# Causal attention with keys on partitions: scores made twice, the row maximum in two extra contraction rows, no transposes of the probabilities

### What is the reference?

```python
h = layernorm(x, gamma1, beta1)
Q, K, V = (heads(h @ W + b) for W, b in ((Wq, bq), (Wk, bk), (Wv, bv)))   # each [B, 16, 512, 32]
scores = jnp.einsum('bhqd,bhkd->bhqk', Q, K) / np.sqrt(32)
scores = jnp.where(causal, scores, -jnp.inf)
attn = jax.nn.softmax(scores, axis=-1)
ctx = jnp.einsum('bhqk,bhkd->bhqd', attn, V).transpose(0, 2, 1, 3).reshape(B, T, C)
x1 = x + ctx @ Wo + bo
h2 = layernorm(x1, gamma2, beta2)
x2 = x1 + gelu(h2 @ W1 + b1) @ W2 + b2          # W1 512 x 2048
return x + gate_score[:, None, None] * (x2 - x)
```

### What was edited?

The scores of a group are made twice. The first pass is as before, and its only reader is the maximum on VectorE; 12 more of the 44 groups of this pass are placed in the first feed-forward layer. When all maxima of a query tile are there, GpSimd scales them by -1/32768 and splits them in two f16 columns, TensorE transposes these to 32 rows, VectorE copies them, and two DMAs put them in rows 96 and 97 of the stacked queries; the same rows of the stacked keys hold 32768. The second pass has keys on partitions and contracts 98 rows, so it yields the scores less the maximum, already transposed. ScalarE takes the exponential of a whole group at once with a constant bias, GpSimd's affine select zeroes what the mask forbids in the block on the diagonal, and the split into high and low reads this tile in SBUF and not a PSUM bank. A column of ones beside each head's values gives the sums of the softmax, and the context is read out in three parts of 6, 6 and 4 heads on two banks, where it was two of 8. The quotas of fillers and the steps of the side jobs are set anew; the output projection's split context lies in a slice of the h2 tiles.

```diff
-QUOTA = [16, 3, 3, 3, 3, 3, 3, 3, 4, 4, 3] + [6] * 10 + [5, 5] + [4] * 10 + [5, 5] + [4] * 3 + [5] * 6 + [6] * 3
+QUOTA = [5] * 8 + [4, 4, 4, 5] * 4 + [5] * 4 + [5, 5, 5, 6] * 4 + [5, 5, 6]
...
+PART_HEADS = [(0, 6), (6, 12), (12, 16)]
+GUARD_ROW, GUARD_SCALE = PARTS * DH, 32768.0
+FEED_USES = [("S", g) for g in range(7)] + [("G", 0)] + [("S", g) for g in range(7, 12)]
+STEP_USES = {0: [("S", 12), ("G", 1), ("S", 13)], 9: [("G", 2), ("S", 29)], 25: [("G", 3)]}
...
+            def guard_rows(i, qt):
+                sp.wait_ge(maxed, NU * i + USES.index(("G", qt)) + 1)
+                for part in range(2):
+                    row = GUARD_ROW + part
+                    sp.dma_start(stacks[row:row + 1, 0, :, :, qt * P:(qt + 1) * P].rearrange("r j d t -> r (j d) t"),
+                                 max_rows[NH * part:NH * (part + 1), :]).then_inc(guarded, 16)
...
-            def negate(i, g):
...
+            def split_max(i, qt):
...
+                pool.tensor_scalar(max_cols[:, 0], row, -1.0 / GUARD_SCALE, None, ALU.mult).then_inc(max_high, 1)
...
+            def select(i, g):
...
+                pool.wait_ge(exp_done, NG * i + g + 1)
+                pool.affine_select(out=own, in_=own, compare_op=ALU.is_ge, fill=0.0, base=0,
+                                   pattern=[[0, heads], [1, P]], channel_multiplier=-1).then_inc(selected, 1)
...
             def probs_high(i, g):
-                act.wait_ge(p_filled, NG * i + g + 1)
-                act.activation(pt_hi[:, g % 3, 0:width], trans_ps[g % 2][:, 0:width], ACT.Copy).then_inc(p_high, 1)
+                act.wait_ge(selected, NG * i + g + 1)
...
+                act.activation(pt_hi[:, g % 3, 0:width], probs[:, g % 3, 0:width], ACT.Copy).then_inc(p_high, 1)
...
             def exps(i, g, first):
-                for a in range(heads):
-                    e = act.activation(probs[:, g % 2, a * width:(a + 1) * width],
-                                       score_ps[g % 2][:, a * width:(a + 1) * width], ACT.Exp,
-                                       bias=nmax[:, g % 2, a:a + 1], scale=exp_scale[:],
-                                       accum_out=sums[:, qt % 2, h0 + a:h0 + a + 1])
...
+                act.activation(probs[:, g % 3, 0:width], trans_ps[g % 2][:, 0:width], ACT.Exp, bias=log_p,
+                               scale=exp_scale).then_inc(exp_done, 1)
...
-            def probs_turn(i, g, first):
...
-                turn(trans_ps[g % 2], [probs[:, g % 2, b * P:(b + 1) * P]
-                                       for b in range(GROUPS[g][2] * (GROUPS[g][0] + 1))], p_filled)
+            def scores_t(i, g, first):
...
+                if g == FIRST[qt]:
+                    pe.wait_ge(guarded, 16 * GUARD_DMAS * (TT * i + qt + 1))
...
+                        last = pe.matmul(trans_ps[g % 2][:, b * P:(b + 1) * P],
+                                         stacks[0:GUARD_ROW + 2, 1, j, dt, kt * P:(kt + 1) * P],
+                                         stacks[0:GUARD_ROW + 2, 0, j, dt, qt * P:(qt + 1) * P],
+                                         start=True, stop=True, skip_group_check=True)
...
+                if kind == "G":
+                    pe.wait_ge(max_split, TT * i + g + 1)
+                    pe.matmul(ps[0:2 * NH, 0:P], max_cols[:].rearrange("p s h -> p (s h)"), ident_h[:], start=True,
+                              stop=True, skip_group_check=True).then_inc(scored, 1)
...
-                        pe.matmul(ps[:, h % HALF], pt_hi[:, g % 3, b], v_all[:, kt, h],
...
+                        pe.matmul(ps[:, h], pt_hi[:, g % 3, b], v_all[:, kt, h0 + a], start=(h == 0 and kt == 0),
+                                  stop=False, skip_group_check=True)
+                        last = pe.matmul(ps[:, h, 0:DH + 2], pt_lo[:, g % 3, b], v_all[:, kt, h0 + a, 0:DH + 2],
...
-                    if s + 1 < NG:
-                        scores(i, s + 1, first)
-                    if 1 <= s <= NG:
-                        probs_turn(i, s - 1, first)
+                    for _ in STEP_USES.get(s, ()):
+                        score_use(i, u, first)
+                        u += 1
+                    if s < NG:
+                        scores_t(i, s, first)
```

More of the change, by code:

```diff
@@ L38 @@
 MASKED = -1e30
-COLS, LATE, CONSTS = 2, 9, 9
+COLS, LATE, CONSTS = 2, 9, 14
 GROUPS = [(qt, h0, max(1, TT // (qt + 1) if qt < 2 else 1))
@@ L47 @@
 LAST = [max(g for g, x in enumerate(GROUPS) if x[0] == qt) for qt in range(TT)]
[L48 to L53, removed]
+PART_HEADS = [(0, 6), (6, 12), (12, 16)]
+VP = len(PART_HEADS)
+VW = 2 * DH + 2
+PART_OF = {h: part for part, (a, b) in enumerate(PART_HEADS) for h in range(a, b)}
+PART_LAST = {(qt, part): max(g for g, x in enumerate(GROUPS) if x[0] == qt and x[1] < PART_HEADS[part][1])
+             for qt in range(TT) for part in range(VP)}
+GUARD_ROW, GUARD_SCALE = PARTS * DH, 32768.0
+FEED_USES = [("S", g) for g in range(7)] + [("G", 0)] + [("S", g) for g in range(7, 12)]
+FEED_FROM = FJ - len(FEED_USES)
+STEP_USES = {0: [("S", 12), ("G", 1), ("S", 13)], 9: [("G", 2), ("S", 29)], 25: [("G", 3)]}
+STEP_USES.update({s: [("S", 12 + 2 * s), ("S", 13 + 2 * s)] for s in range(1, 8)})
+STEP_USES.update({s: [("S", 20 + s)] for s in range(8, 24) if s != 9})
+USES = FEED_USES + [u for s in sorted(STEP_USES) for u in STEP_USES[s]]
+NU = len(USES)
+assert sorted(USES) == sorted([("S", g) for g in range(NG)] + [("G", qt) for qt in range(TT)])
+GUARD_AT = {s: u[1] for s, us in STEP_USES.items() for u in us if u[0] == "G"}
 STEPS = NG + 3
@@ L64 @@
 F_MMS, W_MMS = 3 * FJ, 3 * DK
-QUOTA = [16, 3, 3, 3, 3, 3, 3, 3, 4, 4, 3] + [6] * 10 + [5, 5] + [4] * 10 + [5, 5] + [4] * 3 + [5] * 6 + [6] * 3
+QUOTA = [5] * 8 + [4, 4, 4, 5] * 4 + [5] * 4 + [5, 5, 5, 6] * 4 + [5, 5, 6]
 assert sum(QUOTA) == TT * F_MMS + (TT - 1) * W_MMS and len(QUOTA) == STEPS
-CTX_EVAC = {6: (0, 0), 8: (0, 1), 14: (1, 0), 16: (1, 1), 25: (2, 0), 32: (2, 1), 45: (3, 0), STEPS: (3, 1)}
-assert all(s >= min(HALF_LAST[part] + 5, STEPS) for s, part in CTX_EVAC.items())
-W_AT = {LAST[0] + 8: 0, LAST[1] + 10: 1, LAST[2] + 8: 2}
+CTX_EVAC = {5: (0, 0), 6: (0, 1), 8: (0, 2), 11: (1, 0), 14: (1, 1), 16: (1, 2), 22: (2, 0), 28: (2, 1), 32: (2, 2),
+            38: (3, 0), 44: (3, 1), STEPS: (3, 2)}
+assert all(s >= PART_LAST[part] + 4 for s, part in CTX_EVAC.items())
+CTX_AT = {0: 9, 1: 17, 2: 33}
+W_AT = {11: 0, 24: 1, 37: 2}
 FILLERS = []
@@ L257, in hidden_bank, with value_part @@
             return trans_ps[1] if j == FJ - 1 else dense_ps[j % 2]
+        def value_part(i, qt, part):
+            n, (a, b) = VP * (TT * i + qt) + part, PART_HEADS[part]
+            return n, slice(a, b), value_ps[n % 2][:, 0:VW * (b - a)].rearrange("p (h m) -> p h m", m=VW)
         block = ctx.enter_context(nc.Block())
         STACK_DMAS = 2 * PARTS * HPT
+        GUARD_DMAS = 2
         QKV = 3 * DK
@@ L287, in store_out, with rows_out, steps @@
                 sp.dma_start(out_rows[f, t], out_sb[:]).then_inc(stored, 16)
+            def guard_rows(i, qt):
[4 more added lines that the diff above has]
+                                 max_rows[NH * part:NH * (part + 1), :]).then_inc(guarded, 16)
+            def rows_out(i, t):
+                store_out(i - 1, t)
+                sp.dma_start(base[:, t], x_rows[i, t]).then_inc(res_in[t % 2], 16)
+            def steps(i, nxt, first=False):
+                guard_rows(i, 0)
+                for s in range(STEPS):
+                    if s in GUARD_AT:
+                        guard_rows(i, GUARD_AT[s])
+                    if s in F_EVAC and not first:
+                        rows_out(i, F_EVAC[s])
+                    for job in SIDE[s]:
+                        if job in (("z", 0), ("z", 1)):
+                            load_x(i, nxt, job[1] + 2)
+                    if first and s in W2_LOAD:
+                        half = W2_LOAD[s]
+                        sp.wait_ge(biased, 3)
+                        sp.wait_ge(low_split, SPLITS + DK // 2 * (2 - half))
+                        rows = slice(FJ // 2 * half, FJ // 2 * (half + 1))
+                        sp.dma_start(w2_stage[:, rows], w2_rows[:, rows]).then_inc(w2_in[half], 16)
             def iteration(i, nxt):
@@ L292, in iteration @@
                 load_x(i, nxt, 1)
[L293 to L298, removed]
+                steps(i, nxt)
+                rows_out(i, TT - 1)
             for tile, v in ((bet1, beta1), (gam1, gamma1)):
@@ L313, in _ @@
             sp.dma_start(w1_stage[:, 0:DK // 2], w1_rows[:, 0:DK // 2]).then_inc(w1_in[0], 16)
[L314 to L320, removed]
+            steps(0, 1, True)
             for i in range(1, B - 1):
@@ L347, in inverse_std @@
                 pool.wait_ge(row_stats, n)
-                pool.tensor_tensor(veps[:, which:which + 1], mv[:, which, 1:2], c_eps[:],
+                pool.tensor_tensor(veps[:, which:which + 1], mv[:, which, 1:2], c_eps,
                                    ALU.add).then_inc(row_veps, 1)
```

(76 more changed lines are left out.)

218 lines of the change are left out of this document (113 added, 105 removed).

### What did one profiled run look like?

The page is one execution under the profiler, slowest core; times in us unless marked ns, Lnnn a source line. Parts: engine busy times, 40 slices in busy tenths (PEclk is TensorE's granted clock), DMA queues, the critical chain, the costliest instruction groups (busy, mean ns, idle before and its releaser), DMA issues.

```text
span 2895.4 us, 51029 instructions
## 1 busy us (share of the span) xinstructions
PE 2799.1 (97%) x19966; PEld 1605.9 (55%) x19966; DVE 1850.7 (64%) x3506; ACT 1579.6 (55%) x3619; POOL 542.0 (19%) x1816
## 2 busy tenths in 40 slices
PE   7779999999999999999999999999999999999989
PEld 5554655556465564646556465555646556464644
DVE  3684847658485674847668485775848567484762
ACT  3773736556274654737456383655727455473741
POOL 0220312203031120302113031120303112030220
PEclk9879999999999999999999999999999999999999
DMA  4302020110202011020200202011020201102000
GB/s 132 96 29 52 30 59 23 41 26 30 59 23 66 12 40 39 30 59 23 64 14 27 52 30 59 17 43 30 31 59 23 66 12 33 45 31 59 23 16 15
DMA packets 57214, 117.10 MB, mean 40 GB/s; under 512 B 15248, under 2 KB 15248, under 8 KB 56464
## 3 DMA queue, kind: packets, MB, share of 16 engines
q1 hardware_dynamic: 51296, 112.24, 14.2%
q10 hardware_dynamic: 5680, 1.60, 0.3%
HBM read 46.69 MB, written 16.78 MB: 22 GB/s over the span
## 4 chain that ended last, share of the span: by engine, by line
PE 87%; ACT 6%; DVE 5%; issue 1%; ACTq 1%; POOL 0%; POOLq 0%; DVEq 0%
PE dense L661 22%; PE dense L675 19%; PE dense L634 17%; PE trans L580 9%; PE dense L688 4%; PE score L708 4%; ACT probs L469 4%; PE value L730 3%; PE dense L580 2%; DVE rmax L935 1%; PE trans L661 1%; PE trans L688 1%; PE score L713 1%; DVE pt_lo L855 1%; PE value L733 1%
## 5 line engine op out<-in xcount | busy, mean ns | idle before, releaser
L469 ACT ACTIVATE probs<-score,nmax,exp_scale 128x512 f32<-128x512 f32 (+3 forms) x1024 | 630.9, 628 | 164.0 <-POOL nmax L371 161.7
L675 PE MATMUL dense<-w_hi,g_all 128*128 128x512 f16 x2048 | 669.0, 379 | 2.5 <-DVE out_sb L966 2.5
L935 DVE TENSOR_REDUCE rmax<-score 128x1 f32<-128x384 f32 (+3 forms) x704 | 448.6, 637 | 192.2 <-PE score L713 182.4
L368 POOL TENSOR_TENSOR umax<-log_p,rmax 128x1 f32<-128x1 f32 (+2 forms) x704 | 138.4, 197 | 1714.4 <-DVE rmax L935 1714.3
L855 DVE TENSOR_TENSOR pt_lo<-trans,pt_hi 128x512 f16<-128x512 f32 (+1 forms) x704 | 444.7, 632 | 6.5 <-ACT pt_hi L423 6.5
L423 ACT ACTIVATE pt_hi<-trans 128x512 f16<-128x512 f32 (+1 forms) x704 | 398.3, 566 | 89.3 <-PE trans L580 80.1
L580 PE MATMUL trans<-ident,probs 128*128 128x128 f32 x2560 | 409.0, 279 | 29.2 <-DVE pt_lo L855 25.8
L457 ACT ACTIVATE probs<-dense,b,inv_s 128x512 f32<-128x512 f32 x240 | 186.7, 778 | 427.7 <-PE dense L661 427.7
L675 PE MATMUL dense<-w_lo,g_all 128*128 128x512 f16 x1024 | 388.5, 379 | 0.0
L661 PE MATMUL dense<-h_hi,w_hi 128*128 128x512 f16 x960 | 365.2, 380 | 1.4 <-DVE h_lo L844 1.4
L661 PE MATMUL dense<-h_hi,w_lo 128*128 128x512 f16 x960 | 365.1, 380 | 0.0
(11 more groups left out here) (172 smaller groups left out, 4492.9 us busy)
## 6 DMA issues: line engine op xcount, KB each, us to landing
stacks<-g_all SPq DMA_DIRECT2D x384, 128.0 KB, 2.4
xn<-in_x SPq DMA_DIRECT2D x64, 256.0 KB, 3.0
out<-out_sb SPq DMA_DIRECT2D x64, 256.0 KB, 2.0
base<-in_x SPq DMA_DIRECT2D x60, 256.0 KB, 2.9
g_all<-in_L_cond_W SPq DMA_DIRECT2D x4, 2048.0 KB, 8.4
base<-in_x ACTq DMA_DIRECT2D x2, 512.0 KB, 5.5
stacks<-in_L_cond_Wq SPq DMA_DIRECT2D x1, 1024.0 KB, 8.3
stacks<-in_L_cond_Wk SPq DMA_DIRECT2D x1, 1024.0 KB, 10.8
```

The source lines that it names most:

```text
L469: e = act.activation(probs[:, g % 2, a * width:(a + 1) * width], score_ps[g % 2][:, a * width:(a + 1) * width], ACT.Exp, bias=nmax[:, g % ...
L675: mm = pe.matmul(ff_ps[:], gsrc[:, j, t * P:(t + 1) * P], wsrc[:, j], start=(n == 0), stop=(n == F_MMS - 1))
L935: dve.tensor_reduce(rmax[:, g % 2, 0:heads], ps, AX_X, ALU.max).then_inc(maxed, 1)
```

### What were the times without the change?

| what | value |
| --- | --- |
| median of three runs | 2902.91 us (2897.2 to 2915.19) |
| the profiled execution | 2897.22 us, span 2895.4 us |
| TensorE busy, share of the span | 2799.1 us, 97% |
| VectorE busy | 1850.7 us, 64% |
| ScalarE busy | 1579.6 us, 55% |
| GpSimd busy | 542.0 us, 19% |
| chain that ended last, by engine | PE 87%, ACT 6%, DVE 5%, issue 1% |
| chain, line of the transposes (L580) | PE trans 9%, PE dense 2% |
| GpSimd addition of 128x512 f32 | mean 1267 ns |
| GpSimd affine select of 128x128 f32 (constants) | 292 ns |
| mean granted clock of TensorE | 0.988 of full |

### Faster or slower?

The kernel now needs 1.5% more time.

The changed kernel takes 2946.16 us (median of 4 runs, 2943.96 to 2950.43) against 2901.97 us for the kernel before on the same chip: ratio 1.015, 95% interval 1.0126 to 1.0174. The forecast of 2755 us was wrong in sign and by 191 us.

The account below looks back on a forecast made before the run. TensorE was taken to bound the kernel almost everywhere: 2903 - 141 (cheaper products) + 8 (added transposes and columns) - 20 (ScalarE stall) + 5 (new waits) = 2755 us, range 2712 to 2810.

Parts of the forecast that it names:

- The TensorE saving: Attention on TensorE: 2560 f32 transposes replaced by f16 products, 112 ns to 57 ns each, 141 us saved.
- the forecast's net: TensorE's instructions: 141 us saved, less about 5 us for transposes of maxima and about 3 us for value-product columns.
- The new waits: About 5 us given back: context parts on a third bank turn, the maxima's DMA trip, GpSimd's select of about 0.3 us.
- The stall at the attention's start: Start of each item's attention: a stall of roughly 1.3 us should go with ScalarE's lighter work, 16 x 1.3 = 20 us.
- The trip of the maxima: Maxima's way to the second pass: 64 small transposes, about 5 us; their DMA trip shares about 5 us for new waits.
- the named way to a slower kernel: GpSimd's queue in attention holds selects, 0.27 us lost in each of 44 steps, 16 items: about 2945 us; slower chance 0.06.
- VectorE's load: VectorE has room in the first feed-forward layer, where twelve score products move and relieve it; no time given.

### Why was the prediction wrong?

The forecast took TensorE's instructions as the time of the kernel: it booked their saving in full and gave back 5 us for new waits. That step failed. The saving is there, but in a steady item new idle time of TensorE took all of it back. TensorE was busy for 170.4 us of an item before and for 163.1 in an item of the changed kernel at full clock, 7.4 us less; it idled for 1.7 us before and for 9.4 after, 7.7 more. Two more losses make the kernel slower and not merely even: the stretch up to the first mark (the start-up and the first item's attention) is 23.8 us longer, and in 14 of the 15 items behind it TensorE's granted clock falls to half for some 3.4 us at the attention's start, which costs about 1.5 us each. The table has what the traces of all kernels show of this; "half clock" counts the attentions, out of 15 after the first, at whose start the granted clock falls.

| kernel | us | first mark, us | steady item at full clock, us | half clock |
| --- | --- | --- | --- | --- |
| before | 2901.97 | 242.2 | 172.2 | 0 |
| before, with products as cheap as the second pass's in place of the transposes | 2840.39 | 257.7 | 167.2 | 0 |
| after | 2946.16 | 266.0 | 172.5 (one item) | 14 |
| after, read-out of the output tile first | 2899.80 | 262.6 | 170.6 | 1 |
| after, no extra rows | 2883.56 | 261.2 | 170.0 | 0 |
| after, GpSimd's additions on 8 columns | 2891.36 | 261.5 | 169.4 | 12 |
| after, maxima over 8 columns | 2883.38 | 259.5 | 168.7 | 11 |
| after, no select | 2949.05 | 268.2 | 172.9 | 12 |

- **The TensorE saving.** The forecast priced each replaced transpose at 55 ns saved, 141 us in all. The size was about right: four transposes of 128x128 f32 took 0.45 us and four products of the second pass take 0.23 us, and TensorE's busy time fell by 7.4 us an item where the forecast's net was 8.3. But TensorE was busy all of a 10 us window before, and the forecast concluded that only its own instructions set the time. With the transposes of the kernel before made equally cheap and nothing else changed, that kernel went from 2900.19 to 2840.39 us: 60 us of 141. A steady item gained 4.9 us, since the waits for ScalarE's exponentials and VectorE's low parts grew from 4.0 to 10.7 us in three items. The first mark came 15.6 us later: 3.6 of them before any replaced transpose, where both kernels run the same instructions, and most of the rest with the granted clock, which was 0.82 from 90 to 242 us before and 0.67 with the cheap products, while TensorE's waits grew only from 36.0 to 39.7 us. The first item's attention has no filler products; from 100 to 120 us the clock was 1.00 with the long transposes and 0.50 with the short products. The Trainium skill, page "TensorE: Matmul & The Clock Gate", section "What's actually happening", says of the clock that "the default state is throttled, and activity releases the throttle"; these two windows do not show whether that is the reason, as TensorE was busy for 18.21 and 18.10 of 20 us in them.
- **The new waits.** The forecast gave back 5 us for them in the whole kernel. They are the main cause of the missing gain: TensorE's waits in a steady item rose from 1.3 to 9.3 us, 8.0 us more. The next tile of the second feed-forward layer waits until VectorE has read out the finished one (2.8 us), the attention's first steps wait for the maxima (2.2), and the side jobs' products wait for VectorE's preparation (4.3). With the half clock an item takes 173.9 us where it took 172.2. Of the 48.7 us between the two profiled spans 23.8 are before the first mark, and the rest is this difference in the 15 items behind it.
- **The stall at the attention's start.** The forecast counted 20 us, 1.3 in an item, for a wait for ScalarE that would go. The size was right and the wait went (1.1 us an item before, none after), but at the same place TensorE now waits 2.2 us for the maxima.
- **The order in VectorE's queue.** The forecast did not look at the moved read-out of the finished output tile, which the change put behind the step's low part and maxima, while TensorE's next tile of the second feed-forward layer waits for the bank. With these two lines put back alone the changed kernel took 2899.80 us, 46 us less and even with the kernel before (ratio 0.9992, interval 0.9982 to 1.0001). About 27 us of this is the wait (some 2 us of idle time in an item); about 20 is the clock, which fell at the attention's start in 1 of 15 items and no longer in 14, behind the same waits there. What kept it up is open.
- **The trip of the maxima.** It was taken as nearly free, since it lies steps ahead of its use. At the start of each item's attention it is not: TensorE idled 0.57 us for GpSimd's split of the maxima and 1.64 us for VectorE's, and in most items its products of 512 columns then started 0.43 us apart and not 0.22 for some 3.4 us. Without the extra rows the kernel took 2883.56 us, 63 us less: in an item 1.4 us less idle time, 1.5 us less by the clock and 1.0 us less to do. A rival stands beside it, for these waits and those of the side jobs: the change also set the table of filler products (16 in the attention's first step before, 5 after, behind its two waits) and the steps of the side jobs anew. No run tried another table, so its share is open.
- **GpSimd, the named way to a slower kernel.** The forecast saw the danger in the select held behind GpSimd's other work, and gave about 2945 us for it. The measured 2946.16 us agrees with that number by luck: without the select the kernel took 2949.05 us, so this mechanism had no effect. The danger was beside it. The split now reads both its inputs from SBUF, and where it meets a GpSimd addition it is stretched: one low part of 384 columns took 1.29 us, where 0.55 is usual; it began 0.39 us after a GpSimd addition of 1.26 us and ended 0.42 us behind its end. With both additions cut to 8 columns the kernel took 2891.36 us, 55 us less, the mean of that form fell from 661 to 560 ns, and TensorE's waits for x1's rows and for the context, 2.5 us in an item, disappeared. How much of this is the stretching and how much the additions' own time is not separated. The Trainium skill, page "SBUF — State Buffer", section "Who interferes with whom", says that a VectorE instruction with two SBUF inputs contends with a GpSimd instruction that reads SBUF; the trace agrees, and before the change, with one input in PSUM, the form took 546 ns.
- **VectorE's load.** The forecast counted on room there. With maxima of 8 columns, 308 us less work for VectorE, the changed kernel took 2883.38 us, 63 us less, and an item at full clock 3.8 us less, more than with any other single change; but 19.2 of the 27.9 us of waits in three items stood, most of those for the output tile among them. So load is a part, and a large one. That the rest is order and latency is argued: shorter steps leave the side jobs' chains (statistics on VectorE, root on GpSimd, norm on VectorE, transposes on TensorE), fixed in the table of steps, less time.

The gains of three of the single removals (46 for the read-out, 63 for the extra rows, 55 for the additions) sum to 164 of the 191 us missing, but this counts the half clock of the same items twice, about 20 us. They were not run together, nor with the shortened maxima, so that the rest adds up is not shown either. Up to the first mark the changed kernel lost 23.8 us where the forecast counted on a gain of about 9; cheap products alone account for at most 15.6 of them, and the rest is open.

### What carries over to other kernels?

A busy share near 100% says which engine binds now, not how far behind it the next one is. Before booking a saving on the engine that binds, shorten each step by it, and ask of every chain through the other engines that has a fixed number of steps whether it still fits. When a cheaper scheme moves an operand from PSUM to SBUF or a read-out a few places back in an in-order queue, price that too: here two moved lines made as much difference as the whole measured slowdown. And look at the granted clock item by item before calling a gain the gain of an edit: some 20 of those 46 us were the clock.

### What did the runs show of the hardware?

- A VectorE subtraction of 384 columns with both inputs in SBUF took 1.29 us beside a GpSimd addition of 128x512 and 0.55 us otherwise:

```profile
1389.63 0.55 DVE L943 TENSOR_TENSOR pt_lo<-probs,pt_hi 128x384 f16<-128x384 f32 x1
...
1390.70 1.29 DVE L943 TENSOR_TENSOR pt_lo<-probs,pt_hi 128x384 f16<-128x384 f32 x1
```

```profile
1390.31 1.26 POOL L417 TENSOR_TENSOR x<-base,att 128x512 f32<-128x512 f32 x1
```

- After waits of 0.57 and 1.64 us, with one product between them, TensorE ran at the 1.2 GHz level for some 3.4 us (products of 512 columns 0.43 us apart) in 14 of 15 items of the changed kernel. In the one left the same two waits were followed by products 0.22 us apart, and with the read-out of the output tile first this was so in 14 of 15. Over the four kernels that have both waits the clock fell in 39 of 60 items, with a single wait of 1.76 us there (maxima over 8 columns) in 11 of 15, and with a single one of 0.89 us (no extra rows) in none of 15. What decides it is not shown. The item without it:

```profile
2575.52 0.34 PE L795 MATMUL score<-stacks 96*128 96x384 f16 x1 [1.64 <-DVE rmax L1031]
...
2575.98 0.38 PE L754 MATMUL dense<-w_hi,g_all 128*128 128x512 f16 x1
2576.20 0.38 PE L754 MATMUL dense<-w_lo,g_all 128*128 128x512 f16 x1
```
